# A graph layer on one core: expert layer one as three products of split parts, with earlier edge gathers and a store in two parts

### What does this kernel compute?

```python
xn = _layernorm(x)
x = x + gnn(xn, edge_index, edge_weight1) + mix(xn)
x = x + ffn(_layernorm(x))

# gnn: per edge e = (i, j)
msg = silu(concat(h[i], h[j], d2) @ mW1 + mb1)
msg = silu(_layer_norm(msg, ln_g, ln_b) @ mW2 + mb2)
agg = segment_sum(msg, i)
y = silu(concat(h, agg) @ uW1 + ub1) @ uW2 + ub2

# ffn: 8 experts, the best 2 of each token
xn = (x - mu) * rsqrt(var + EPS) * gamma + beta
top_vals, top_idx = top_k(xn @ Wr + br, 2); w = softmax(top_vals)
for e in range(8):
    h = gelu(xn @ W1[e] + b1[e])          # 256 -> 512
    y = y + (h @ W2[e] + b2[e]) * w_full[..., e, None]   # 512 -> 256
```

### What does the change do?

Layer one of the experts takes three products of split parts. ScalarE rounds `W1` to a lead part (`w1_lead`) after the last router product; GpSimd subtracts it to get `w1_rest`. For each slot VectorE copies the scaled and transposed rows to a lead part (`slot_xH`) and subtracts to get the rest (`slot_xR`), at the end of its step, for slot `n+1`. The rest of `W2` is now made by VectorE within its steps, after step 0. `W2` is loaded during the node update rather than after it, its bias after the routing lists, and the residual is stored to the totals in two parts, the first during the node update. In the edge loop the gathers go out eight units ahead instead of six, with a wait and a one-element operation between the two gathers of a pair.

```diff
@@ -245,16 +245,20 @@
         w1_sb = at("w1_sb_t", [128, NE, KD, HID], F32, "src_hi")
+        w1_rest = at("w1_rest_t", [128, NE, KD, HID], F32R, "src_hi")
+        w1_lead = at("w1_lead_t", [128, NE, KD, HID], F32R, "weights")
         b1_bc = at("b1_bc_t", [128, NE, HID], F32, "src_hi", 32768)
-        w2_sb = at("w2_sb_t", [128, NE, HC, D], F32, "blocks")
-        w2_rest = at("w2_rest_t", [128, NE, HC, D], F32R, "blocks")
-        w2_lead = at("w2_lead_t", [128, NE, HC, D], F32R, "weights")
-        b2_bc = at("b2_bc_t", [128, NE, D], F32, "blocks", 32768)
+        w2_sb = at("w2_sb_t", [128, NE, HC, D], F32, "blocks", 7168)
+        w2_rest = at("w2_rest_t", [128, NE, HC, D], F32R, "blocks", 7168)
+        w2_lead = at("w2_lead_t", [128, NE, HC, D], F32R, "res")
+        b2_bc = at("b2_bc_t", [128, NE, D], F32, "work", 18432)
         slot_x = [at(f"slot_x{i}", [128, D], F32, "work", 1024 * i) for i in range(4)]
         slot_xT = [at(f"slot_xT{i}", [128, KD, 128], F32, "work", 4096 + 1024 * i) for i in range(2)]
         slot_h = [at(f"slot_h{i}", [128, HID], F32, "work", 6144 + 2048 * i) for i in range(2)]
         slot_hT = [at(f"slot_hT{i}", [128, HC, 128], F32R, "work", 10240 + 2048 * i) for i in range(2)]
-        slot_hR = [at(f"slot_hR{i}", [128, HC, 128], F32R, "work", 24576 + 2048 * i) for i in range(2)]
+        slot_hR = [at(f"slot_hR{i}", [128, HC, 128], F32R, "work", 30720 + 2048 * i) for i in range(2)]
+        slot_xH = [at(f"slot_xH{i}", [128, KD, 128], F32R, "work", 26624 + 1024 * i) for i in range(2)]
+        slot_xR = [at(f"slot_xR{i}", [128, KD, 128], F32R, "work", 28672 + 1024 * i) for i in range(2)]
         slot_y = [at(f"slot_y{i}", [128, D], F32, "work", 14336 + 1024 * i) for i in range(2)]
...
@@ -602,13 +608,27 @@
                          b1.rearrange("e h -> (e h)").partition_broadcast(128)).then_inc(w1_in, 16)
+            def load_w2(some):
+                for e in some:
+                    sp.dma_start(w2_sb[:, e], W2[e].rearrange("(k p) n -> p k n", p=128)).then_inc(w2_in, 16)
+
+            def store_x(T):
+                for P in (slice(0, 112), slice(112, NP)):
+                    sp.dma_start(totals[0][0:N].rearrange("(p t) d -> p t d", p=NP)[P, T], res[P, T]).then_inc(total_in, 16)
+
+            sp.wait_ge(x2_ok, 12)
+            store_x(slice(0, 12))
+            sp.wait_ge(aggT_ps, len(CH))
+            load_w2(range(0, 4))
+            sp.wait_ge(hid_pre, len(CH))
+            load_w2(range(4, NE))
             sp.wait_ge(x2_ok, NB)
-            for e in range(NE):
-                sp.dma_start(w2_sb[:, e], W2[e].rearrange("(k p) n -> p k n", p=128)).then_inc(w2_in, 16)
+            store_x(slice(12, NB))
+            sp.wait_ge(xm_out, 80)
+            sp.wait_ge(list_read, KT // BATCH)
+            sp.wait_ge(rows_ok, 1)
             sp.dma_start(b2_bc[:].rearrange("p e n -> p (e n)"),
-                         b2.rearrange("e n -> (e n)").partition_broadcast(128)).then_inc(w2_in, 16)
-            for P in (slice(0, 112), slice(112, NP)):
-                sp.dma_start(totals[0][0:N].rearrange("(p t) d -> p t d", p=NP)[P], res[P]).then_inc(total_in, 16)
+                         b2.rearrange("e n -> (e n)").partition_broadcast(128)).then_inc(upd_w_in, 16)
             for i in range(2):
@@ -705,9 +725,10 @@
             pool.wait_ge(mixG_sb, KD)
+            pool.wait_ge(w_lo_ok, SIDE_LO)
             for i in range(2):
                 pool.wait_ge(dst_out[i], 16 * N_DST[i])
-            AHEAD_UNITS = 6
+            AHEAD_UNITS = 8
             pool.memset(minus_half[:], -0.5).then_inc(token_ok, 1)
@@ -740,9 +761,12 @@
                     stage(ahead, slot % TURN, i + slot // TURN)
-                roots(m, k, ahead + 2 - TURN)
+                roots(m, k, ahead + 1 - TURN)
                 for q in range(2):
                     if here(ahead + q, UNITS):
+                        if q and (not isinstance(m, int) or ahead + 2 - TURN > 0):
+                            pool.wait_ge(msg1n_sb, ahead + 2 - TURN)
+                            pool.tensor_tensor(gap_col[:, k // 2:k // 2 + 1], minus_half[0:1, 0:1], minus_half[0:1, 0:1], ALU.add)
                         gather((slot + q) % TURN)
@@ -783,6 +807,9 @@
                 store_rows(g)
+            for e in range(NE):
+                pool.wait_ge(w_hi_ok, W1_LEAD + e)
+                pool.tensor_tensor(w1_rest[:, e], w1_sb[:, e], w1_lead[:, e].bitcast(F32), ALU.subtract).then_inc(w_lo_ok, 1)
 
...
@@ -1143,12 +1170,14 @@
                 if here(m_, SLOT_TILES):
-                    pe.wait_ge(sxT_sb, m_ + 1)
+                    pe.wait_ge(sx_parts, m_ * 2 + 2)
                     after(pe, sh_pre, m_ - 1)
+                    w = lambda t, c: t[:, bass.ts(ex["wide", k], 1), c, :].rearrange("p a n -> p (a n)")
                     for c in range(KD):
-                        m = pe.matmul(bank(1 + k % 2, HID), slot_xT[k % 2][:, c, :],
-                                      w1_sb[:, bass.ts(ex["wide", k], 1), c, :].rearrange("p a n -> p (a n)"),
-                                      start=(c == 0), stop=(c == KD - 1))
+                        pe.matmul(bank(1 + k % 2, HID), slot_xH[k % 2][:, c, :], w(w1_lead, c), start=(c == 0), stop=False)
+                        pe.matmul(bank(1 + k % 2, HID), slot_xH[k % 2][:, c, :], w(w1_rest, c), start=False, stop=False)
+                        m = pe.matmul(bank(1 + k % 2, HID), slot_xR[k % 2][:, c, :], w(w1_lead, c), start=False,
+                                      stop=(c == KD - 1))
                     m.then_inc(sh_ps, 1)
@@ -1374,9 +1403,15 @@
             A(wtmp[0:NP], wtmp[0:NP], ACT.Exp).then_inc(exp_ok, 1)
-            act.wait_ge(w2_in, 16 * (NE + 1))
+            act.wait_ge(w1_in, 16 * (NE + 1))
+            act.wait_ge(logit_ps, NB)
             for e in range(NE):
-                A(w2_lead[:, e], w2_sb[:, e], ACT.Copy).then_inc(w2_lead_ok, 1)
+                A(w1_lead[:, e], w1_sb[:, e], ACT.Copy).then_inc(w_hi_ok, 1)
+            act.wait_ge(w2_in, 16 * NE)
+            act.wait_ge(total_in, 64)
+            act.wait_ge(xm_ok, NB)
+            for e in range(NE):
+                A(w2_lead[:, e], w2_sb[:, e], ACT.Copy).then_inc(w_hi_ok, 1)
 
@@ -1390,7 +1425,7 @@
                     act.wait_ge(sxT_ps, m_ + 1)
-                    after(act, sh_ps, m_ - 1)
+                    after(act, sx_parts, m_ * 2 - 2)
                     for c in range(KD):
@@ -1884,11 +1919,7 @@
 
-            for e in range(NE):
-                dve.wait_ge(w2_lead_ok, e + 1)
-                dve.tensor_tensor(w2_rest[:, e], w2_sb[:, e], w2_lead[:, e].bitcast(F32), ALU.subtract).then_inc(w2_rest_ok, 1)
             dve.wait_ge(w1_in, 16 * (NE + 1))
-            dve.wait_ge(w2_in, 16 * (NE + 1))
 
@@ -1914,13 +1945,28 @@
                         dve.wait_ge(sz_sb, m_)
                         some = min(4, SLOT_TILES + 2 - n) if isinstance(n, int) else 4
                         dve.tensor_copy(gate_now[:, 0:some], gate[:, bass.ds(n, some)]).then_inc(gate_ok, 1)
+                    if isinstance(n, int) and m_ == 0:
+                        dve.wait_ge(upd_w_in, 64)
                     dve.wait_ge(sy_ps, m_ + 1)
                     after(dve, sz_sb, m_ - 1)
                     dve.tensor_tensor(slot_y[k % 2][:], bank(5 + k % 2, D),
                                       b2_bc[:, bass.ts(ex["late", k], 1), :].rearrange("p a n -> p (a n)"), ALU.add)\
                        .then_inc(sy_sb, 1)
-
-            steps(dve, slots_step, 0, SLOT_TILES + 2, 2, SLOT_TILES // 4 - 1, 4)
+                m_ = n + 1
+                if here(m_, SLOT_TILES):
+                    dve.wait_ge(sxT_sb, m_ + 1)
+                    after(dve, sh_ps, m_ - 1)
+                    high, rest, both = slot_xH[(k + 1) % 2], slot_xR[(k + 1) % 2], slot_xT[(k + 1) % 2]
+                    dve.tensor_copy(high[:], both[:]).then_inc(sx_parts, 1)
+                    dve.wait_ge(sx_parts, m_ * 2 + 1)
+                    dve.tensor_tensor(rest[:], both[:], high[:].bitcast(F32), ALU.subtract).then_inc(sx_parts, 1)
+                if isinstance(n, int) and n == 0:
+                    for e in range(NE):
+                        dve.wait_ge(w_hi_ok, W2_LEAD + e)
+                        dve.tensor_tensor(w2_rest[:, e], w2_sb[:, e], w2_lead[:, e].bitcast(F32), ALU.subtract)\
+                           .then_inc(w2_rest_ok, 1)
+
+            steps(dve, slots_step, -1, SLOT_TILES + 2, 2, SLOT_TILES // 4 - 1, 4)
 
             for g in range(5):
                 F = slice(PART * g, PART * (g + 1))
```

More of the change, by code:

```diff
@@ L330, in gps_layer @@
         minus_half = s("minus_half", [128, 4])
+        gap_col = at("gap_col_t", [1, TURN // 2], F32, "edges", 6784)
         stage_idx = s("stage_idx", [128, G * TURN], I32)
@@ L441, in gps_layer @@
             "sxT_ps", "sxT_sb", "sh_ps", "sh_pre", "sh_sb", "shT_ps", "shT_lead", "shT_sb", "sy_ps", "sy_sb"))
-        w2_lead_ok, w2_rest_ok = sem("w2_lead_ok"), sem("w2_rest_ok")
```

(6 more changed lines are left out.)

### Where does the old version spend its time?

One profiled execution on the slowest core, in us unless ns is written; L12 is line 12 of the kernel. 1 busy time (PEld: TensorE's weight loads), 2 busy tenths in 40 slices (PEclk: granted clock), 3 DMA queues, 4 the chain that ended last, 5 costly groups with the idle time before them and its releaser, 6 DMA issues.

```text
span 1453.4 us, 32115 instructions
## 1 busy us (share of the span) xinstructions
PE 1303.7 (90%) x8815; PEld 1134.9 (78%) x8816; DVE 1141.5 (79%) x3430; ACT 920.8 (63%) x1848; POOL 878.6 (60%) x885
## 2 busy tenths in 40 slices
PE   3688899996999999999999999999998749999991
PEld 1377778886999999999999999999876546777770
DVE  6999778835999999999999999999944694444442
ACT  0966444524878878878788888887752525556560
POOL 2278773034887778777777887778600215666651
PEclk7678999997999999999999999999999978999996
DMA  3911100021333333333333333337940273444437
GB/s 120 192 34 40 33 13 22 1 67 57 114 105 98 106 104 101 100 107 103 103 98 107 102 101 98 111 98 92 88 178 0 68 261 60 69 68 66 68 54 279
DMA packets 71232, 133.94 MB, mean 92 GB/s; under 512 B 23097, under 2 KB 43839, under 8 KB 70666
## 3 DMA queue, kind: packets, MB, share of 16 engines
q0 software_dynamic: 36560, 77.33, 24.0%
q1 hardware_dynamic: 33832, 52.62, 11.9%
q10 hardware_dynamic: 780, 3.24, 0.6%
HBM read 107.71 MB, written 25.29 MB: 92 GB/s over the span
## 4 chain that ended last, share of the span: by engine, by line
PE 74%; DVE 14%; DMA 5%; ACT 3%; issue 3%; POOL 1%; DVEq 0%; ACTq 0%; POOLq 0%; SPq 0%
PE ps L1051 12%; PE ps L812 9%; PE ps L1149 7%; PE ps L1025 6%; PE ps L1029 6%; PE ps L1024 6%; PE ps L1041 6%; DVE place_val_t L1546 2%; DMA msg_t<-dst_table,stage_idx 2%; PE ps L1178 2%; PE ps L1177 2%; PE ps L1179 2%; PE ps L878 2%; PE ps L1082 2%; PE ps L1113 2%
## 5 line engine op out<-in xcount | busy, mean ns | idle before, releaser
L732 POOL DMA_INDIRECT msg_t<-dst_table,stage_idx x448 | 444.7, 993 | 128.8 <-issue 126.4
L1024 PE MATMUL ps<-w_hi_t,msg1T_hi_t 128*128 128x256 f32 x896 | 252.4, 303 | 0.0
L1316 ACT ACTIVATE msg1n_t<-msg_t,nw_b,nw_y 128x256 f32<-128x256 f32 x448 | 242.4, 590 | 0.0
L1328 ACT ACTIVATE msg_t<-msg_t 128x512 f32<-128x512 f32 x224 | 141.7, 633 | 149.8 <-DVE msg_t L1710 149.2
L1025 PE MATMUL ps<-w_lo_t,msg1T_hi_t 128*128 128x256 f32 x896 | 234.2, 283 | 0.0
L1051 PE MATMUL ps<-msg_t,hot_t 128*125 128x256 f32 x896 | 230.4, 379 | 0.0
L1029 PE MATMUL ps<-w_hi_t,msg1T_lo_t 128*128 128x256 f32 x896 | 179.9, 282 | 0.0
L1025 PEld LDWEIGHTS ps<-w_lo_t,msg1T_hi_t 128*128 128x128 f32 x896 | 171.9, 192 | 0.0
L1024 PEld LDWEIGHTS ps<-w_hi_t,msg1T_hi_t 128*128 128x128 f32 x896 | 170.3, 190 | 0.0
L1705 DVE BATCH_NORM_STATS2 est<-msg_t 128x6 f32<-128x256 f32 x448 | 166.1, 412 | 1.2 <-ACT msg_t L1328 1.2
L1051 PEld LDWEIGHTS ps<-msg_t,hot_t 128*125 128x125 f32 x896 | 152.0, 187 | 13.8 <-ACT msg_t L1323 0.2
(11 more groups left out here) (366 smaller groups left out, 3013.8 us busy)
## 6 DMA issues: line engine op xcount, KB each, us to landing
near_rows<-row_list SPq DMA_DIRECT2D x44, 320.0 KB
w_sb_t<-in_L_ffn_W_dram SPq DMA_DIRECT2D x16, 512.0 KB, 8.8
msg_t<-dst_table,stage_idx POOLq DMA_INDIRECT x448
res_t<-in_x_dram SPq DMA_DIRECT2D x1, 3125.0 KB
total<-zero_chunks_t SPq DMA_DIRECT2D x1, 3125.0 KB, 27.8
dst_table<-dst_stage SPq DMA_DIRECT2D x25, 125.0 KB
xm_table<-xm_t POOLq DMA_DIRECT2D x5, 625.0 KB, 7.7
sum_a_t<-total SPq DMA_DIRECT2D x5, 625.0 KB, 10.8
```

The source lines that it names most:

```text
L732: pool.indirect_dma_start(out=msg1[:, k, j, :], out_offset=None, in_=dst_table, in_offset=bass.IndirectOffsetOnAxis(stage_idx[:, G * k + j ...
L1024: pe.matmul(o[j], part(msg1T_hi, j, c), w2_hi[:, c, :], start=(c == 0), stop=False)
L1316: m = A(msg1n[:, (kl + 1) % 2, j, :], msg1[:, kk, j, :], ACT.Identity, bias=nw_b[:, kk, j:j + 1], scale=nw_y[:, kk, j:j + 1])
L1328: A(v, v, ACT.Silu).then_inc(msg1_sb, 1)
```

### How long did it take before?

| | |
|---|---|
| median of 3 runs | 1454.92 us (1452.05 to 1455.78) |
| the profiled execution | 1455.28 us, span 1453.4 us |
| mean granted TensorE clock | 0.946 of full speed |
| busy: TensorE, VectorE, ScalarE, GpSimd | 90%, 79%, 63%, 60% |
| chain that ended last | 74% TensorE, 14% VectorE, 5% DMA |
| W1 products (L1149) | 110.0 us busy |

### Faster or slower?

The edit cost 7.4% of the run time.

| | before | changed |
|---|---|---|
| median | 1453.81 us (8 runs, 1451.63 to 1455.78) | 1560.99 us (8 runs, 1556.93 to 1564.31) |
| ratio | 1 | 1.0737, 95% interval 1.0722 to 1.0752 |
| span of the profiled execution | 1453.4 us | 1558.8 us |
| busy: TensorE, VectorE | 90%, 79% | 83%, 76% |
| mean granted TensorE clock | 0.946 | 0.942 |

The change costs 107 us. The slices of the page show where TensorE went idle: the last third, where the slots are.

A forecast was written before the change was run, and what follows sets the result against it. TensorE was taken to set the pace in the 56 expert-slot steps. Net 0.9 to 1.1 us a step, about 54 us, and some 6 us at the start were added; forecast 1512 us, range 1486 to 1550.

The forecast's parts named there:

- The main cause: Expert slots: VectorE's copy and subtraction for the next slot wait behind TensorE's last product, a serial gap in each step.
- The term of a step: Expert slots: the gap less the saving, net 0.9 to 1.1 us a step, about 54 us over 56 steps.
- The gap: Each slot step: start, slot_y, copy, subtraction and handing over on VectorE hold TensorE up, 1.35 us in all.
- the saving: Layer one in each slot: six products of 0.21 to 0.25 us replace four pieces, 0.2 to 0.45 us less.
- The edge loop: Edge loop: TensorE busy nine tenths or more of every slice, so earlier gathers have next to nothing to remove.
- The start of the slots: Between slots 0 and 1: w2_rest, eight VectorE subtractions of 1.2 us, delays the start by some 6 us more.
- The clock: TensorE with gaps could lose clock; little expected at some 70% busy, no separate time, only the range widened upward.
- The other side: Expert slots: both VectorE operations hide beneath layer two, leaving 0.43 us times 56 saved, 1431 us; chance of faster 0.05.

### Why was the prediction wrong in size?

It forecast a slower kernel, 1512 us with a range of 1486 to 1550 us, and 1561 us was measured. The direction and the main mechanism were right. Its two terms, 54 us for the steps of the slots and 6 us for their start, come to 60 us (the forecast itself is 57 us above the kernel before), where the measured loss is 107 us. Of the 46 us that are missing by the two profiled executions, the steps account for 14, the start of the slots for 5, and two stages that had no term for 27: the routing with 16 and the edge loop with 11.

**The main cause, foreseen.** VectorE makes the lead and rest parts of the next slot's rows at the end of its step, behind an addition that waits for TensorE's last product, while TensorE's next step begins with the product that needs those parts. So 1.37 to 1.50 us of TensorE's idle time came into every step. With only the order on VectorE changed, so that the same copy and subtraction came before the rest part of the previous slot, the kernel took 1484.8 us, 76 us less: some 70% of the loss. That no arithmetic was taken away shows that it is the order and not the work.

**The term of a step was too small.** Forecast was a gap of 1.35 us less a saving of 0.2 to 0.45 us, so 0.9 to 1.1 us a step and 54 us in all. Measured are 5.18 us a step against 3.89 us, 1.3 us more, and 68 us over 52 steps. The gap was nearly as forecast; the saving was the mis-sized part. Layer one fell only from 1.72 us in four pieces to 0.49 + 5 x 0.23 = 1.64 us in six. Five of the six products came at the pace that was forecast, but the first takes 0.49 us in the chain.

With VectorE's order changed and the gap gone, a step takes 3.86 us on average, 0.03 us less than before, and the 52 steps 198.3 us instead of 201.0 us. That is what the kernel gained, but not what the products save by themselves, for the parts still come a little late. In three steps of four (the fourth holds the turn of the loop) the first product starts 0.13 to 0.15 us after the end of the subtraction, as with the gap, and 0.28 us after the start of the product before it, where it was 0.12 us in the kernel before. The rows of the next slot are transposed, scaled, copied and subtracted in the same step, and this path is as long as the step. In five steps near the ends of the stage it starts after 0.19 to 0.24 us, again 0.14 us behind the subtraction, and the step takes 3.64 to 3.67 us instead of 3.73 us. An estimate from the starts of TensorE's instructions in this kernel, with six products at 0.23 us, 0.57 us for the transposes and 1.51 us for layer two, is 3.46 us for a step whose parts are ready in time. The kernel before took 3.80 us in such a step, so the saving would be some 0.33 us, as forecast. No run shows it.

**Routing was left out of the sum, and cost 16 us.** The prediction did not price GpSimd's eight subtractions for the rest of W1 at all. They run from 1174.7 to 1193.6 us, beside VectorE's routing, which is on the path that sets the end. VectorE's casts and additions of 8 columns took 2.3 us each instead of 0.17 us, about one for each subtraction of GpSimd; the eight operations that were stretched took 17.9 us instead of 2.2 us. With those subtractions put on VectorE behind the routing the casts took 0.17 us again, the stretch from the first cast to the end of the lists 27.8 us instead of 43.4 us, and the kernel 1552.05 us, 9 us less, although VectorE then had 9 us more work of its own. One operation in the middle of the stretch, whose second input is in PSUM, kept its 0.16 us. The Trainium skill, page "SBUF — State Buffer", section "Who interferes with whom", says that VectorE and GpSimd share a pair of ports as an exclusive lock: VectorE takes it with copies, casts and operations with a scalar in their two-port modes and needs it for operations with two inputs in SBUF, and whoever issues first has it for the whole instruction. By that rule an 8-column operation waits for a whole one of GpSimd's, and the trace agrees, with 2.3 us against 2.36 us, and with the 0.16 us of the one with an input in PSUM.

**The edge loop was said to have next to nothing to gain, and it lost 11 us.** The step looked only at what earlier gathers could remove, since TensorE was busy throughout, and not at what the new depth and its waits add. The loop took 746.1 us against 734.9 us. With gathers six ahead again it took 735.5 us and the kernel 1550.0 us; with six ahead and the new one-element operation left in, 737.1 us (one run). So the depth costs 9 to 10 us and the operation under 2 us. That ScalarE held the power operation was the first reason given; with that wait moved the loop still took 746.5 us, so this fell. In TensorE's program the loss shows as 7.7 us of waits for ScalarE's normalised rows, 21 of them between 370 and 1070 us, against none with six ahead and no new operation. What makes ScalarE late at that depth stays open.

**The start of the slots was priced at 6 us and cost 11 us.** The rest of W2 now stands between slots 0 and 1 on VectorE, 9.16 us in all, and TensorE stands idle for 6.7 us ahead of layer one of slot 2. From the first fetch to layer one of slot 3 it takes 30.7 us instead of 19.4 us; the parts of the first slots on VectorE add to it (2.3 us ahead of slot 0), and so does a lower clock.

**The clock.** That TensorE with gaps would lose clock was thought possible and only widened the range. At the start of the slots the clock stayed low for longer. The first product of layer one took 0.79 us in slots 0 to 2 and 0.49 us in slot 3, while in the kernel before only slots 0 and 1 were slow (3.78 and 3.57 us for the four pieces, then 1.98 us). So layer one of one slot more ran at the lower level of 1.2 GHz, after 6.7 us in which TensorE stood idle: the granted clock in slot 2's layer one was 0.50 (1243.3 to 1246.0 us), and 1.00 in the kernel before (1208.5 to 1212.0 us). What this alone cost was not measured. In the steady steps the clock held. Between 1300 and 1400 us it is busy 71% of the time at the full granted clock, by busy time, granted clock, DMA share and GB/s of that stretch:

```profile
1300.00:1400.00 100.00, 71.12 (x459) 61.34 (x457) 46.33 (x104) 45.04 (x97) 48.86 (x38) 1.00 0.31 51
```

**The other side.** The strongest way to a faster kernel was that both VectorE operations hide beneath layer two, with only a saving of 24 us left, to end at 1431 us. With the order changed they hide but for some 0.16 us a step, and the kernel still took 1484.8 us. With the routing and the edge loop put right as well it took 1463.0 us, 0.7% over the kernel before (interval 0.46% to 0.9%). Of the 24 us that the branch counted on, 3 us appeared in the steps.

### What carries over to other kernels?

When work for the next tile is added to an engine in a software pipeline, look where in its program order it stands: behind an operation that waits for the bottleneck's last instruction it becomes a serial gap in every step, though the engine has idle time earlier in the same step. After such a move look again at what the work waits for and when the next engine starts: here the parts still ended 0.14 us ahead of the product that used them, and most of the saving did not appear. Price every operation that a change adds, also on the engine that seems free: GpSimd beside VectorE's short operations cost 16 us here for 19 us of work "in the shadow". A deeper prefetch is not free where its buffer is only just released in time, least of all where next to nothing waits for the data: in the kernel before VectorE waited 1.5 us for gathered rows in 700 us of the loop.

### What did the runs show of the hardware?

VectorE operations of 8 columns with all inputs in SBUF took 1.44 us (the first) and then 2.08 to 2.28 us beside GpSimd's subtractions of 128x1024 in SBUF, and 0.17 us without them; the profile counts the blocked time as busy time of the VectorE instruction, with no idle time before it.

Six products of 512 columns in fp32r took 1.64 us in the chain, four pieces of plain float32 with 512 columns 1.72 us, at the full granted clock: splitting gained 5% here. Behind the first, products of this kind follow at 0.23 us, and the plain pieces at 0.43 us; the first took 0.49 us in the chain, with the long gap ahead of it and without.

TensorE kept the granted clock of 1.00, its 2.4 GHz level, at 71% busy with a gap of about 1.4 us in every 5.2 us. It was at 0.50 between 1227 and 1233 us, where the slots begin, and again between 1243.3 and 1246.0 us, behind 6.7 us without a product.
